# Attention probabilities transposed by DMA instead of by TensorE

### What does this kernel compute?

```python
def attn(x, Wq, Wk, Wv, Wfc, bfc, gamma, beta):
    q = jnp.einsum('bnd,dk->bnk', x, Wq)
    k = jnp.einsum('bnd,dk->bnk', x, Wk)
    v = jnp.einsum('bnd,dv->bnv', x, Wv)
    scores = jnp.einsum('bnk,bmk->bnm', q, k) * scale
    scores = jnp.where(causal, scores, -jnp.inf)
    att = jax.nn.softmax(scores, axis=-1)
    out = jnp.einsum('bnm,bmv->bnv', att, v)
    out = _layer_norm(out + v, gamma, beta)
    return jnp.einsum('bnv,vo->bno', out, Wfc) + bfc

x = x + _layernorm(attn(_layernorm(x), ...))
x = x + _layernorm(ffn(_layernorm(x), ...))
```

### Which lines change?

The 8 (or 6, 4, 2) TensorE transposes of a unit and the copy from `psT` to `PT` are gone, with their two semaphores. ScalarE issues one transposing DMA from `P` to `PT` for each unit, right after the exponential. `PT` has three buffers instead of two, with a semaphore for each; the exponential of unit u waits until the transfer of unit u-2 has landed, since it overwrites its `P`, and the value product waits for its own unit's transfer. The constant `betB`, used once, shares its memory with a buffer of the weight stage.

```diff
--- before.py
+++ after.py
@@ -111,7 +111,6 @@
         lora = sb("lora", [128, NCH * NLR], BF16)
         l2 = sb("l2", [128, D], BF16)
         cc = sb("cc", [128, D], BF16)
-        betB = sb("betB", [128, NCH * 128], BF16)
         ident = sb("ident", [128, 128], BF16)
         maskb = sb("maskb", [128, 256], BF16)
         gamT = sb("gamT", [128, NCH], F32)
@@ -120,7 +119,7 @@
         qT = sb("qT", [128, NCH * 512], BF16)
         acc = sb("acc", [128, TG * D], F32)
         P = [sb(f"P{i}", [128, 1024], BF16) for i in range(2)]
-        PT = [sb(f"PT{i}", [128, 1024], BF16) for i in range(2)]
+        PT = [sb(f"PT{i}", [128, 1024], BF16) for i in range(3)]
         tokb = sb("tokb", [128, TG * D], BF16)
         xs = [sb(f"xs{i}", [128, D], F32) for i in range(3)]
         xhat = [sb(f"xhat{i}", [128, D], BF16) for i in range(2)]
@@ -151,6 +150,7 @@
         wfc = sb("wfc", [128, NCH * D], BF16, st0)
         wvt = [sb(f"wvt{i}", [128, D], BF16, st0) for i in range(2)]
         bfcB = sb("bfcB", [128, D], F32, st0)
+        betB = wvt[1]
         st0.close()
         ring = [sb(f"ring{i}", [128, NCH * D], BF16) for i in range(RING)]
         aT = sb("aT", [128, TG * D], BF16)
@@ -168,6 +168,7 @@
         d_vst = [sem(f"d_vst{i}") for i in range(2)]
         d_kst = sem("d_kst")
         d_mst = sem("d_mst")
+        d_pt = [sem(f"d_pt{i}") for i in range(3)]
         d_ring = [sem(f"d_ring{i}") for i in range(RING)]
         d_xo = [sem(f"d_xo{i}") for i in range(TG)]
         d_xr = [sem(f"d_xr{i}") for i in range(2)]
@@ -180,7 +181,6 @@
         p_w2 = sem("p_w2")
         p_q = sem("p_q")
         p_s = sem("p_s")
-        p_pt = sem("p_pt")
         p_av = sem("p_av")
         p_yt = sem("p_yt")
         p_o = sem("p_o")
@@ -198,7 +198,6 @@
         a_q = sem("a_q")
         a_p = sem("a_p")
         a_al = sem("a_al")
-        a_pt = sem("a_pt")
         a_yt = sem("a_yt")
         a_ro = sem("a_ro")
         a_na = sem("a_na")
@@ -360,20 +359,16 @@
                                        rhs=maskb[:], start=False, stop=True)
                 mm.then_inc(p_s, 1)
 
-            def probs(u):
-                need(a_p, u + 1)
-                transposes(P[u % 2], UNITS[u][4], p_pt, a_pt, u + 1)
-
             def values(u):
                 g, ib, b, t, nk = UNITS[u]
-                need(a_pt, u + 1)
+                need(d_pt[u % 3], 16 * (u // 3 + 1))
                 need(*ring_use(("V", g, b)))
                 v = ring[slot(("V", g, b))]
                 claim(2, v_acc, u + 1)
                 for k in range(nk):
                     for h in range(2):
                         mm = pe.matmul(out=ps[2][:, h * 512:(h + 1) * 512],
-                                       lhsT=PT[u % 2][:, k * 128:(k + 1) * 128],
+                                       lhsT=PT[u % 3][:, k * 128:(k + 1) * 128],
                                        rhs=v[:, k * D + h * 512:k * D + (h + 1) * 512],
                                        start=k == 0, stop=k == nk - 1)
                 mm.then_inc(p_av, 1)
@@ -469,8 +464,6 @@
                     ks = pre_tiles(g, u - u0)
                     for k in ks[:1]:
                         pre(k)
-                    if u - 1 >= u0:
-                        probs(u - 1)
                     if u - 2 >= u0:
                         values(u - 2)
                     for k in ks[1:]:
@@ -478,7 +471,6 @@
                 if g == 0:
                     weights()
                 yt(g, 0)
-                probs(u1 - 1)
                 values(u1 - 2)
                 yt(g, 1)
                 av_o(g, 0, 0)
@@ -573,7 +565,7 @@
                 g, ib, b, t, nk = UNITS[u]
                 act.wait_ge(v_max, u + 1)
                 if u >= 2:
-                    act.wait_ge(p_pt, u - 1)
+                    act.wait_ge(d_pt[(u - 2) % 3], 16 * ((u - 2) // 3 + 1))
                 new = mrun[:, 2 * t + ib % 2:2 * t + ib % 2 + 1]
                 old = mrun[:, 2 * t + (ib + 1) % 2:2 * t + (ib + 1) % 2 + 1]
                 act.activation(out=P[u % 2][:, 0:nk * 128], in_=ps[u % 2][:, 0:nk * 128],
@@ -582,12 +574,12 @@
                 if ib > 0:
                     act.activation(out=al[:, u % 4:u % 4 + 1], in_=old, func=AF.Exp, scale=-1.0,
                                    bias=new).then_inc(a_al, 1)
-
-            def pt_copy(u):
-                if u >= 2:
-                    act.wait_ge(p_av, u - 1)
-                n = UNITS[u][4] * 128
-                tcopy(PT[u % 2][:, 0:n], n, p_pt, u + 1, a_pt)
+                if u >= 3:
+                    act.wait_ge(p_av, u - 2)
+                act.wait_ge(a_p, u + 1)
+                act.dma_start_transpose(
+                    out=PT[u % 3][:, 0:nk * 128].rearrange("p (t k) -> p t k", k=128),
+                    in_=P[u % 2][:, 0:nk * 128]).then_inc(d_pt[u % 3], 16)
 
             def yt_copy(g, e):
                 t = TORD[e]
@@ -651,8 +643,6 @@
                         x_rstd(k + 1)
                     b = nt
                     nt += len(ks[:1])
-                    if u - 1 >= u0:
-                        pt_copy(u - 1)
                     exps(u)
                     for k in ks[:1]:
                         x_copy(k, b % 2)
@@ -670,7 +660,6 @@
                     act.activation(out=w2[:, 7 * D:8 * D], in_=ps[0][:],
                                    func=AF.Copy).then_inc(a_w2, 1)
                 yt_copy(g, 0)
-                pt_copy(u1 - 1)
                 yt_copy(g, 1)
                 yt_copy(g, 2)
                 o_rstd(g, 0)
```

### Where does the old version spend its time?

The page is one execution under the profiler, slowest core; times in us unless marked ns, Lnnn a source line. Parts: engine busy times, 40 slices in busy tenths (PEclk is TensorE's granted clock), DMA queues, the critical chain, the costliest instruction groups (busy, mean ns, idle before and its releaser), DMA issues.

```text
span 2034.8 us, 26335 instructions; the slowest of 8 cores (2006.6 to 2034.8 us)
## 1 busy us (share of the span) xinstructions
PE 1661.5 (82%) x9136; PEld 821.6 (40%) x9136; DVE 934.2 (46%) x1639; ACT 736.4 (36%) x1321; POOL 69.1 (3%) x127
## 2 busy tenths in 40 slices
PE   3334498798699769986999779998999988999984
PEld 1112244344344334443444334444444444444441
DVE  2212725465456454545536453354433463433463
ACT  1122244344343433343433443334333343333342
POOL 3000000100100000001000000000100001000000
PEclk8567799899899989998999989999999999999996
DMA  9986511561573166316633164431434413434101
GB/s 191 198 237 226 174 62 43 186 226 63 172 232 136 63 220 215 133 54 205 213 149 116 73 224 169 166 125 62 166 127 163 159 70 126 164 125 166 42 22 42
DMA packets 58210, 290.16 MB, mean 143 GB/s; under 512 B 7504, under 2 KB 7648, under 8 KB 47840
## 3 DMA queue, kind: packets, MB, share of 16 engines
q1 hardware_dynamic: 39168, 234.90, 33.4%
q0 software_dynamic: 18912, 53.58, 10.5%
HBM read 247.12 MB, written 52.43 MB: 147 GB/s over the span
## 4 chain that ended last, share of the span: by engine, by line
PE 59%; DMA 11%; DVE 11%; ACT 8%; issue 5%; DVEq 5%; ACTq 1%; SPq 0%; POOL 0%; POOLq 0%
PE psC L375 22%; PE psA L355 8%; PE psB L355 8%; DMA kscr<-s_xT 7%; PE psT L288 5%; DVEq L718 4%; PE psB L300 4%; PE psA L300 3%; PE psC L300 3%; DVE s_bns L716 3%; DMA s_xs<-xkv 2%; DVE s_acc L804 2%; ACT s_fb L538 2%; PE psA L336 2%; PE psB L336 2%
## 5 line engine op out<-in xcount | busy, mean ns | idle before, releaser
L375 PE MATMUL psC<-s_ring,s_PT 128*128 128x512 bf16 x2112 | 494.1, 387 | 5.8 <-DVE s_acc L771 4.9
L546 ACT ACTIVATE s_PT<-psT 128x1024 bf16<-128x1024 bf16 (+2 forms) x144 | 137.2, 953 | 500.8 <-PE psT L288 500.7
L375 PEld LDWEIGHTS psC<-s_ring,s_PT 128*128 128x128 bf16 x2112 | 205.0, 100 | 235.1 <-issue 26.5
L771 DVE SCALAR_TENSOR_TENSOR s_acc<-s_acc,s_al,psC 128x1024 f32<-128x1024 f32 x112 | 143.4, 1280 | 267.7 <-PE psC L375 267.7
L355 PE MATMUL psA<-s_ring,s_qT 128*128 128x512 bf16 x1088 | 248.9, 382 | 1.3 <-ACT s_qT L569 1.3
L355 PE MATMUL psB<-s_ring,s_qT 128*128 128x512 bf16 (+1 forms) x1088 | 243.0, 378 | 0.0
L288 PE MATMUL psT<-s_ident,s_xhat 128*128 128x128 bf16 x512 | 49.3, 254 | 204.1 <-DVE s_xhat L738 151.0
L524 ACT ACTIVATE s_lns<-s_lns,s_cst 128x1 f32<-128x1 f32 x192 | 56.1, 292 | 366.7 <-DVE s_lns L723 197.3
L355 PEld LDWEIGHTS psB<-s_ring,s_qT 128*128 128x128 bf16 x1088 | 109.3, 101 | 123.4 <-issue 11.1
L355 PEld LDWEIGHTS psA<-s_ring,s_qT 128*128 128x128 bf16 x1088 | 106.6, 98 | 129.4 <-issue 4.3
L288 PEld LDWEIGHTS psT<-s_ident,s_xhat 128*128 128x128 bf16 x512 | 38.4, 114 | 227.3 <-issue 226.2
(11 more groups left out here) (143 smaller groups left out, 1917.0 us busy)
## 6 DMA issues: line engine op xcount, KB each, us to landing
s_ring<-kscr SPq DMA_DIRECT2D x36, 2048.0 KB, 8.2
s_ring<-vscr SPq DMA_DIRECT2D x36, 2048.0 KB, 9.4
s_xs<-xkv SPq DMA_DIRECT2D x64, 512.0 KB, 6.9
vscr<-s_xhat SPq DMA_DIRECT2D x64, 256.0 KB, 5.7
kscr<-s_xT SPq DMA_DIRECT2D x64, 256.0 KB, 3.6
s_xres<-xkv POOLq DMA_DIRECT2D x32, 512.0 KB, 4.6
out<-s_fb POOLq DMA_DIRECT2D x32, 512.0 KB, 2.9
s_ring<-mscr SPq DMA_DIRECT2D x7, 2048.0 KB, 7.8
```

What stands on the lines that cost most here:

```text
L375: mm = pe.matmul(out=ps[2][:, h * 512:(h + 1) * 512], lhsT=PT[u % 2][:, k * 128:(k + 1) * 128], rhs=v[:, k * D + h * 512:k * D + (h + 1) * ...
L546: act.activation(out=dst, in_=psT[nt % 2][:, 0:n], func=AF.Copy).then_inc(done, 1)
L771: v.scalar_tensor_tensor(out=a, in0=a, scalar=f, in1=ps[2][:], op0=ALU.mult, op1=ALU.add).then_inc(v_acc, 1)
```

### What were the times without the change?

| | before |
|---|---|
| median of 3 executions | 2028.56 us (2028.36 to 2212.36) |
| the profiled execution's own time | 2036.38 us |
| its span on the slowest core (core 7) | 2034.8 us |
| spans of the 8 cores | 2006.6 to 2034.8 us |
| TensorE busy (matmuls) | 1661.5 us, 82% |
| VectorE busy | 934.2 us, 46% |
| ScalarE busy | 736.4 us, 36% |
| GpSimd busy | 69.1 us, 3% |
| DMA | 290.16 MB, mean 143 GB/s |
| granted TensorE clock, mean of a core | 0.918 to 0.932 |

### What did the forecast say?

Away from the ends of the row blocks TensorE was taken to bound the kernel, without gaps. 2028.6 - 59 (transposes) + 15 (block starts) + 10 (issue and ring-load meetings) = 1995 us, range 1955 to 2130 us.

### Faster or slower?

Slower: a run takes 4.7% more time than it did.

The changed kernel takes 2123.62 us (median of 4 executions, 2118.32 to 2174.2) where the kernel before takes 2028.46 us: a ratio of 1.0472, 95% interval 1.0431 to 1.0514. It is slower by 4.7%, and the forecast of 1995 us, 1.6% faster, went the wrong way; the time lies inside the range of 1955 to 2130 us, near its upper end.

The account below looks back on a forecast made before the run.

Parts of the forecast that it names:

- The gain from TensorE: Mid-block, taking the transposes of 132 full units off TensorE's path saves 0.45 us each, 59 us in all.
- A transfer lands in 5 us, issue included: Each transposing transfer of up to 256 KB was estimated at 5 us, against 3.6 us for a plain 256 KB store.
- the 10 us for the meetings: 10 us added for transfers meeting a 2 MB ring load and for issue on ScalarE's queue in early blocks.
- The slack of 7.8 us: Mid-block, 7.8 us are free between the transpose and its value product, so the transfer is hidden.
- The starts of the blocks: Only 3.1 us are free there, so a 5 us landing adds 1.9 us at each of 8 blocks, about 15 us.
- Issue on ScalarE: In early blocks ScalarE's queue also serves the input tiles; issue there shares 10 us with transfers meeting ring loads.
- The strongest way to the other side: Transfers beside ring loads take 8.5 us, over the unit's 7.4, pacing every unit: about 2170 us; slower by over 2%: 0.33.

### Why was the prediction wrong?

**Main cause.** The kernel got 4.7% slower because transposing transfers that run beside other large transfers land late: outside the diagonal blocks 24 of 112 took 12 to 20 us, not the 3.1 us that they need alone, while the schedule leaves 10.4 us from issue to use. TensorE then stands in front of the value product, 118 us in 31 waits, where the value product had 5.8 us of idle time ahead of it before. Two runs put numbers to it. With the transposition left out altogether the kernel takes 0.9796 of the time before. With a plain copy of the same bytes, packets, queue and waits it takes 0.9986. So a transfer at this place costs 1.9% (39 us) whatever it does, the transposing of it costs another 4.9% (99 us), and what is saved on TensorE is 2.0% (41 us): 39 + 99 - 41 = 97 us slower, 95.7 us before rounding. The sum comes out by construction, since the same three ratios are in it. The 99 us are good to about 9 us by the intervals; the 39 and the 41 us both hang on the run without transposition and can be off by 14 us.

**The gain from TensorE: right in kind, its size at most as forecast.** The prediction had 132 full units (a unit is one query tile against one block of 1024 keys) times 0.45 us = 59 us. The mid-block period fell from 7.35 to 6.91 us, and without any transposition the kernel gained 57 us in the profiled spans, 41 us (28 to 55) by the ratio.

**"A transfer lands in 5 us, issue included": right alone, wrong in company, and this is the step that failed.** The prediction took 5 us for each transfer against 7.8 us of slack and so had it hidden in mid-block. A 256 KB transposing transfer lands in 3.1 us when nothing else moves, less than assumed. But 24 of the 112 outside the diagonal blocks, all of them beside a 2 MB load of the key and value ring, took more than 12 us, up to 20.4 us. The prediction set 10 us aside for all such meetings and the issue together; the blocks after the diagonal ones alone cost 99 us against the run without transposition. It priced the transfer by its bytes (a plain 256 KB store, 3.6 us), and the 10 us for the meetings came from no row. The page before had what was needed to ask: 36 ring loads of 2 MB for keys and 36 for values, in flight for 8.2 and 9.4 us in the median, about one for every two units, and a slack of the same size.

The trace shows what goes on when a small-packet transfer is late: in 3 us beside a ring load 62 of its 256 byte packets went out with 62 ring packets of 16 KB, one for one, and a ring packet takes 611 ns, one of the transfer 18 ns. With the plain copy it was 24 against 24 in 1 us. Cutting the ring loads to 2 KB packets beside the plain copy brought the typical colliding landing from 10.5 to 8.3 us. For the transposing transfer this wasn't tried. There something is added: 1885 of its 256 byte packets stay open for more than 500 ns, against none of the plain copy's, and the packets of its queue take 14.4% of the time of 16 engines against 7.7%. What keeps them open no run isolated.

Alone the transposing transfer is as fast as the plain copy, 3.1 against 3.0 us. Beside other transfers it isn't: where a ring load follows within 1 us the median landing is 13.4 against 10.8 us, and the kernel takes 99 us more.

**The slack of 7.8 us: too small, and no help.** Counted from the issue it was 10.4 us. The landings are not spread around 5 us: 31 of the 112 outside the diagonal blocks lie about 3 us, 54 between 4 and 10.4 us, and 24 over 12 us, past either figure.

**The starts of the blocks: right place, wrong size.** The prediction added 1.9 us at each of 8 groups, about 15 us. The trace has first landings of 8.7 to 18.2 us in groups 1 to 7, while 2 MB of attention and residual rows are being loaded from GpSimd's queue. The way into a group's first value product got 27 us longer than in the kernel before, all groups together, and is 40 us longer than in the run without transposition. With a plain copy and these loads held back the first landings fell to 2.9 to 4.5 us and the starts got 51 us shorter, but the held-back loads cost 67 us in the following block, and the kernel went from 0.9986 to 1.0016 of the time before.

**Issue on ScalarE: not isolated, small at most.** 1.25 us for each transfer lie in ScalarE's idle time, 5.5 us ahead of an exponential in mid-block. The plain copy spends as much there, so the issue is no part of the 99 us. What it may have in the 39 us was not measured.

**The strongest way to the other side: half right.** It had each unit paced by a transfer of 8.5 us, 2170 us in all. No unit is paced by throughput: a transfer alone needs 3.1 of 6.91 us. It is lateness against a slack that costs, of 27 transfers in 112 in the blocks after the diagonal one.

### What carries over to other kernels?

A transfer put on the path is to be priced by what runs beside it, not by its bytes: list the large transfers of the stretch, their packet size, their time in flight and how soon they follow the issue, and compare the late landing, not the median, with the slack from issue to use (here 6.9 us in the median of 144, over 12 us in 24 of 112, slack 10.4 us). Of 20 transfers issued less than 1 us ahead of a 2 MB load, 19 landed here when that load did or at most 0.6 us behind it. A transposing DMA of 256 byte packets beside 2 MB prefetches of 16 KB packets is the worst pairing seen here, 13.4 us in the median of these 20 against 10.8 us of the plain copy; the same transposes on TensorE cost 0.45 us a unit and waited 9.8 us in the whole kernel. Moving the other transfers elsewhere needs slack to move them to: the row loads held back here made the starts 51 us shorter and the second block of the groups 67 us longer.

### What did the runs show of the hardware?

- A 256 KB transposing transfer inside on-chip memory, 128x1024 bf16, lands 3.1 us after the start of its issue, which takes 1.25 us of them, as fast as a plain copy in 256 byte pieces (3.0 us). Over the whole kernel its packets took 14.4% of the time of 16 DMA engines, those of the copy 7.7%.
- The issue itself takes 1.25 us in the median, more than 2 us in 25 of 144, and up to 8.4 us. In 23 of the 25 the transfer before was still under way at the end of the issue; the one of 8.4 us is the second of its group, issued at 958.2 us, and the first landed at 971.0 us.
- After the wait of 12.55 us at the last group's start the granted clock was 0.74 in the next 10 us (0.50 from 1786 to 1790 us, as from 1780 us on in the wait), and then 1.00; 15 matmuls took 5.68 us there where 15 take 3.40 us in mid-block. Columns: stretch, its length, busy time of each engine, granted clock (0.74 and 1.00), DMA share, GB/s.

```profile
1786.00:1796.00 10.00, 8.52 (x33) 3.84 (x35) 1.62 (x3) 1.33 (x4) 0.00 (x0) 0.74 0.24 60
1796.00:1806.00 10.00, 9.95 (x47) 4.47 (x46) 4.32 (x7) 1.39 (x3) 0.00 (x0) 1.00 0.57 199
```

- After a wait of 2.55 us in mid-block nothing of the kind was seen: the matmuls behind it kept 3.61 us for 16, and the granted clock of the 10 us from 1614 us on is 1.00.
